# Moving the variance arithmetic of three layer normalisations from VectorE to GpSimd in a four-stage graph network kernel

## The chip, the cores and the metric

The kernel runs on one core of a Trainium2 chip. The metric is the device time of one execution in microseconds (us). Within the core five engines work side by side: PE (TensorE, matrix products), DVE (VectorE), ACT (ScalarE), POOL (GpSimd) and SP, which here only issues transfers. Each engine runs its own instructions strictly in the order in which they stand; the engines wait for each other through counters (semaphores).

## The reference, cut to what matters

The input is 64 graphs of 128 nodes with 128 features each, and a 128 x 128 adjacency matrix for each graph. Four layers follow each other, and each ends in a residual sum and a layer normalisation without gain or bias:

```python
def _layernorm(x, axis=-1, eps=1e-05):
    m = jnp.mean(x, axis=axis, keepdims=True)
    v = jnp.var(x, axis=axis, keepdims=True)
    return (x - m) / jnp.sqrt(v + eps)
...
x = _layernorm(x + _L0_gnn_ref(x, adj, ...))   # attention with softmax over the neighbours
x = _layernorm(x + _L1_gnn_ref(x, adj, ...))   # three rounds of messages, each through a GRU cell
x = _layernorm(x + _L2_gnn_ref(x, adj, ...))   # attention with softmax, then ELU
x = _layernorm(x + _L3_gnn_ref(x, adj, ...))   # sigmoid edge weights from products of features
```

The change touches the first three of these normalisations: how `v + eps` is put together from partial sums.

## The kernel before, in words

Four graphs form a group of 512 columns (`GB = 4`, `NG = 16` groups), and two groups form a pair; a stage works through `PAIRS = 8` pairs in a software pipeline. A "round" here is one step of that pipeline: every engine does its part for several pairs at once, each a few rounds behind the one before. In this text a pair's number is written p, from 0 to 7. All data stay in SBUF between the stages. There is no scheduler: the order on each engine is that of the code, and the rounds are partly unrolled and partly loops (`Fori`).

The stages are: loading the input; the first attention (`G0` semaphores); the GRU stage (`GR`), with the second normalisation (`L1`) laid into its last third; the second attention (`G2`); and the last stage (`L3`), whose first rounds overlap with the last rounds of the second attention.

One normalisation of a pair goes like this, with the lines of the profile in brackets:

- DVE takes `bn_stats` of each of the 8 graphs of a pair (L912, in the GRU stage L1113). That gives for the even and the odd half of a row a mean and a sum of squared deviations, in the small tile `stats`.
- DVE combines the halves in four small operations on 8 or 16 columns: the difference of the means (L917, tile `mdif`), the sums (L918, `msum`), the square of the difference times P/4 (`ln_square`, reported on the helper line L902, tile `mdif2`, which the trace prints as `mdif`), and their total with eps (`ln_total`, L902, tile `pvar`). The increment of `agg` tells POOL.
- POOL's `ln_rstd` raises the variance to the power -1/2 (L1226, `ipow`), scales it twice (L1228, L1229) and makes the shift (L1231).
- The rows are scaled and shifted into `X`: by DVE in the two attention stages (`ln_norm`, L938, 8 operations of 128 columns for a pair), by ACT in the GRU stage (L830).

What stands around this on the engines:

- First attention. DVE in a round: maximum of the scaled and unscaled scores (L1008), row maxima (L1012), `rden` and `nmx` (L1015, L1018), `ln_norm` of the pair two rounds back (L938), the residual sum `Y` (the stt at L902), `ln_stats`. POOL in a round: two sums into `HT` (L1238), two differences into `NP` (L1243), which wait for ACT's copies of the normalised rows, then `ln_rstd`. ACT takes its copies of `X` (L635, NP<-X) behind the eight exponentials (L707) of the round, which wait for `nmx`.
- GRU stage. POOL makes for each group `d` (L1253) and `z*d` (L1256); DVE adds that into `HT` (L1081), then the message remainder (L1086), the remainder of the state (L1091), the gate products (L902, L1099), and in the normalising rounds the residual sum (L1110) and `bn_stats` (L1113). `ln_rstd` stands on POOL between the two `gru_round` calls of a loop iteration, ahead of the next L1253.
- Second attention. DVE: L1040, L1044, `ln_norm` (L938), L1054 (input of ELU, semaphore `neg`), L1061 (residual sum), L1067, L1070, `ln_stats`. POOL: L1277 (waits for `neg`), L1281 (two each of 512 columns), then `ln_rstd`.
- In the rounds where the last stage overlaps, DVE has L1161 and L1151 of that stage behind `ln_stats`.

Of the kernel before, what the change touches and what calls it, by code (L numbers as in the profile page):

```python
# [5 lines left out]
F32 = mybir.dt.float32  # L6
# [5 lines left out]
ALU = mybir.AluOpType  # L12
# [33 lines left out]
def graph_kernel(nc, x, adj, W0, a0, wl, w_ih, w_hh, b_ih, b_hh, W2, a2, k0, k1, k2, k3, bias3, out):  # L46
    with ExitStack() as ctx:
        def sb(name, shape, dt):
            return ctx.enter_context(nc.sbuf_tensor(name, shape, dt))
# [4 lines left out]
        def sems(stage, names):  # L54
            return {n: sem(f"{stage}_{n}") for n in names.split()}
# [123 lines left out]
        NLAST = KINDS + 1  # L179
        TAIL = " y bn part sqr agg pw rstd shift norm tr"  # L180
        I = sems("in", "a1 z0 z2 cat kt kev tr xth xtl")
        G0 = sems("g0", "e wh pt pv small leaky gmx nmx exp ptev whev rden xh xl tev ht" + TAIL)
        GR = sems("gr", "kq q rg zg hn gi r z qh ql hh hl t1 t2 n d zd h")
        L1 = sems("l1", "sum xt ztf" + TAIL)
        G2 = sems("g2", "e wh pt pv small leaky gmx exp ptev whev rden ht ru neg eu relu res" + TAIL)
        L3 = sems("l3", "g e c small lk al pv xb xc" + TAIL)
        L3["xc"] = s_out

# [711 lines left out]
        def _(eng):  # L900
# [26 lines left out]
                stt(pvar[:, h, :], msum[:, h, :, 1], P * EPS, mdif2[:, h, :], ALU.add, ALU.add).then_inc(S["agg"], 1)  # L927

            def ln_stats(S, p, h):
                for part in (ln_sums, ln_parts, ln_square, ln_total):  # L930
                    part(S, p, h)

            def ln_norm(S, i):
                eng.wait_ge(S["shift"], at(i))
# [5 lines left out]
                    last.then_inc(S["norm"], 1)  # L940

            credit(eng, I, "a1 z2 kev xtl")
            credit(eng, G0, "leaky gmx nmx rden y bn part sqr agg norm")
            credit(eng, GR, "t1 t2 h ql hl")
            credit(eng, L1, "y bn part sqr agg")
            credit(eng, G2, "leaky gmx rden whev neg y bn part sqr agg norm")
            credit(eng, L3, "g c lk y bn part sqr agg")
            eng.sem_inc(GR["hl"], NG)

# [153 lines left out]
            def norm_step(p, h, u, live):  # L1103
                if live(0):
                    g = p * 2 + u
                    if not live(1) and u == 0:
                        eng.wait_ge(G0["norm"], ALL)
                    eng.wait_ge(L1["sum"], at(g))

                    tt(HT[:, g, :], PS[:, 2, :], flat(X[:, g]), ALU.add).then_inc(L1["y"], 1)  # L1110
                    eng.wait_ge(L1["y"], at(g))
                    for b in range(GB):
                        last = eng.bn_stats(stats[:, h, u * GB + b, :], HT[:, g, cols(b)])  # L1113
                    if u:
                        last.then_inc(L1["bn"], 1)
                        for step in (ln_parts, ln_square, ln_total):
                            step(L1, p, h)

            eng.wait_ge(I["tr"], ALL)
            pipelined(eng, PAIRS, 3, first_attention, gru_first(gru_round))  # L1120
# [80 lines left out]
        def _(eng):  # L1201
# [12 lines left out]
            for m, v in ((idf, 1.0), (idh, 1.0), (maskI, MASKED)):  # L1214
                eng.affine_select(out=m[:], in_=m[:], compare_op=ALU.not_equal, fill=v, base=0,
                                  pattern=[[-1, P]], channel_multiplier=1).then_inc(s_id, 1)
            credit(eng, G0, "pw rstd shift xl ht")
            credit(eng, GR, "d zd")
            credit(eng, L1, "pw rstd shift")
            credit(eng, G2, "pw rstd shift relu res")  # L1220
            credit(eng, L3, "xb pw rstd shift")


            def ln_rstd(S, p, h):
                eng.wait_ge(S["agg"], at(p))
                tt(ipow[:, h, :], pvar[:, h, :], half[:], ALU.pow).then_inc(S["pw"], 1)  # L1226
                eng.wait_ge(S["pw"], at(p))
# [101 lines left out]
```

## Time and profile before

| | |
|---|---|
| median of 3 runs | 587.95 us (585.05 to 588.31) |
| the profiled execution | 588.45 us, of which the span of the instructions is 586.4 us |
| DVE, PE, ACT, POOL busy | 80%, 80%, 73%, 54% of the span |
| mean TensorE clock granted | 0.91 of full speed |
| first attention | about 56 to 152 us of the span |
| GRU stage | about 152 to 411 us, normalisations from about 314 |
| second attention | about 411 to 528 us, overlapping the last stage from about 503 |

A row of a timeline gives the start of an instruction in us from the span's start, its duration, the engine, the line, the operation, what it writes and reads, how many instructions were merged, and in brackets how long the engine had been idle before it and what ended that. Merged rows of one line run back to back; the duration is then that of all of them. Neighbouring instructions of one engine overlap by some 0.1 us in these records.

### The profile page before, as it was taken

The page shows a single profiled execution, that of the slowest core. Times are in us where ns is not written, and L with a number is a line of the kernel's source. Part 1 is how long each engine was busy: PE and PEld are TensorE (multiplying, and loading weights), DVE is VectorE, ACT ScalarE, POOL GpSimd, SP SyncE. Part 2 cuts the span into 40 slices and gives each one's busy share as a digit, 9 for nine tenths or more (in the row PEclk, how much of TensorE's full clock was granted, in tenths as well). Part 3 has the DMA queues.
Part 4 walks back from the last instruction along what each step waited for, and adds up shares of the span by engine and source line. Part 5 has one row for each costly group of instructions (what it writes and reads, how often), then busy time and mean ns, then how long its engine had stood idle before and what let it go on. Part 6 is the DMA issues. An engine that isn't in the chain of part 4 may idle for free.

```text
span 586.4 us, 11462 instructions
## 1 busy us (share of the span) xinstructions
PE 467.1 (80%) x3195; PEld 320.1 (55%) x3195; DVE 472.0 (80%) x1094; ACT 425.7 (73%) x990; POOL 317.7 (54%) x320
## 2 busy tenths in 40 slices
PE   1677998975689999999999899864999786665762
PEld 1555777763345555555455455433788675555651
DVE  2992999998469888888889988872269999889882
ACT  3884897883468888677667599887498888535884
POOL 1000166566266666656666567772057767756772
PEclk9977998977899999999999899975899999779885
DMA  8940000000012332233220000000000000001233
GB/s 224 296 109 1 2 1 3 1 0 0 1 37 54 61 64 54 56 66 59 54 54 18 0 2 2 1 1 1 2 1 2 1 1 1 1 0 37 73 94 89
DMA packets 62734, 22.33 MB, mean 38 GB/s; under 512 B 36576, under 2 KB 62688, under 8 KB 62688
## 3 DMA queue, kind: packets, MB, share of 16 engines
q1 hardware_dynamic: 61200, 21.05, 15.8%
q10 hardware_dynamic: 1488, 0.72, 0.5%
q8 instruction: 22, 0.36, 0.3%
q14 instruction: 24, 0.20, 0.1%
HBM read 9.18 MB, written 4.19 MB: 23 GB/s over the span
## 4 chain that ended last, share of the span: by engine, by line
PE 33%; DVE 31%; POOL 10%; issue 7%; ACT 6%; DVEq 1%; POOLq 0%; ACTq 0%
PE PS L331 33%; DVE X L938 7%; POOL ipow L1226 6%; DVE stats L912 5%; DVE WK L902 3%; ACT WK L851 2%; DVE WK L1061 2%; DVE mdif L902 2%; ACT TP L635 2%; DVE mdif L917 2%; POOL WK L1256 1%; POOL WK L1253 1%; DVE HT L1081 1%; DVE gmx L1012 1%; DVE stats L1113 1%
## 5 line engine op out<-in xcount | busy, mean ns | idle before, releaser
L331 PE MATMUL PS<-TP,HW 128*128 (+1 forms) x432 | 111.8, 387 | 12.2 <-DVE WK L902 11.0
L1226 POOL TENSOR_TENSOR ipow<-pvar,half 128x8 f32<-128x8 f32 x32 | 56.7, 1772 | 111.6 <-DVE pvar L902 111.5
L331 PE MATMUL PS<-WK,CW 128*128 128x512 f16 x432 | 110.9, 384 | 0.0
L635 ACT ACTIVATE WK<-PS 128x512 f32<-128x512 f32 (+1 forms) x144 | 77.7, 589 | 21.5 <-PE PS L331 16.5
L1253 POOL TENSOR_TENSOR WK<-HT,WK 128x512 f32<-128x512 f32 x48 | 61.9, 1289 | 57.9 <-ACT WK L783 54.5
L1256 POOL TENSOR_TENSOR WK<-WK 128x512 f32<-128x512 f32 x48 | 74.5, 1552 | 3.8
L1091 DVE TENSOR_TENSOR TP<-HT,TP (+1 forms) x48 | 57.7, 1203 | 20.1 <-ACT TP L635 19.0
L331 PEld LDWEIGHTS PS<-WK,CW 128*128 128x128 f16 (+1 forms) x432 | 42.9, 99 | 52.9 <-issue 3.3
L331 PEld LDWEIGHTS PS<-TP,HW 128*128 128x128 f16 x432 | 40.9, 99 | 53.9 <-issue 11.9
L804 ACT ACTIVATE WK<-PS,brz 128x512 f32<-128x512 f32 x48 | 32.8, 683 | 33.7 <-PE PS L331 33.7
L1277 POOL TENSOR_TENSOR WK<-WK 128x512 f32<-128x512 f32 x16 | 28.5, 1799 | 43.9 <-DVE WK L1054 43.9
L938 DVE TENSOR_SCALAR X<-WK,rstd,shift 128x128 f32<-128x128 f32 (+1 forms) x128 | 45.9, 430 | 7.1 <-POOL shift L1231 6.7
L341 PE MATMUL PS<-idf,X 128*128 128x128 f32 x192 | 36.9, 334 | 18.0 <-ACT X L830 10.4
L1081 DVE TENSOR_TENSOR HT<-WK 128x512 f32 (+1 forms) x48 | 34.9, 727 | 12.2 <-POOL WK L1256 12.0
L635 ACT ACTIVATE TP<-HT (+1 forms) x48 | 30.2, 628 | 16.5 <-DVE HT L1081 15.7
L331 PE MATMUL PS<-WK 128*128 128x128 f32 x256 | 37.7, 308 | 5.0 <-ACT WK L635 5.0
L341 PEld LDWEIGHTS PS<-idf,X 128*128 128x128 f32 x192 | 27.3, 171 | 23.9 <-ACT X L830 16.2
L912 DVE BATCH_NORM_STATS2 stats<-WK 128x6 f32<-128x128 f32 x192 | 38.9, 273 | 0.0
L331 PEld LDWEIGHTS PS<-WK 128*128 128x128 f32 x256 | 34.7, 218 | 7.5 <-ACT WK L635 7.4
L902 DVE SCALAR_TENSOR_TENSOR WK<-PS,bhn,WK 128x512 f32<-128x512 f32 x48 | 35.5, 739 | 2.5 <-ACT WK L792 2.5
L635 ACT ACTIVATE TP<-PS 128x512 f16<-128x512 f32 (+3 forms) x48 | 33.7, 735 | 4.4 <-PE PS L341 4.0
L792 ACT ACTIVATE WK<-PS,brz 128x512 f32<-128x512 f32 x48 | 32.7, 682 | 5.3 <-PE PS L331 3.7
(128 smaller groups left out, 1081.3 us busy)
## 6 DMA issues: line engine op xcount, KB each, us to landing
WK<-in_adj_dram SPq DMA_DIRECT2D x16, 256.0 KB, 5.3
X<-in_x_dram SPq DMA_DIRECT2D x16, 256.0 KB, 5.4
out_dram<-WK SPq DMA_DIRECT2D x16, 256.0 KB, 2.3
NP<-TP SPq DMA_TRANSPOSE x32, 3.0
NP<-in_L_gnn_w_ih_dram ACTq DMA_DIRECT2D x1, 192.0 KB, 4.4
NP<-in_L_gnn_w_hh_dram ACTq DMA_DIRECT2D x1, 192.0 KB, 6.2
NP<-in_L_gnn_weight_dram ACTq DMA_DIRECT2D x1, 192.0 KB, 7.3
NP<-in_L_gnn_W_dram ACTq DMA_DIRECT2D x2, 64.0 KB, 3.0
```

The costliest lines, as they stand in the source:

```text
L331: return eng.matmul(o, lhsT, rhs, start=start, stop=stop, skip_group_check=True)
L341: last = eng.transpose(PS[:, bank, cols(b)], slot[:, cols(b)], idf[:])
L635: return eng.activation(o, i, ACT.Copy, scale=scale)
L804: eng.activation(WK[:, 4 + u, :], PS[:, 5, :], ACT.Sigmoid, bias=brz[:, 1:2], scale=1.0 / WS).then_inc(GR["z"], 1)
L902: return eng.scalar_tensor_tensor(out=o, in0=a, scalar=s, in1=b, op0=op0, op1=op1)
L912: last = eng.bn_stats(stats[:, h, u * GB + b, :], ln_slots(S, h)[1][u][:, cols(b)])
L938: last = eng.tensor_scalar(X[:, i * 2 + u, b, :], Y[0][u][:, cols(b)], rstd[:, 0, k:k + 1], shift[:, 0, k:k + 1], ALU.mult, ALU.add)
L1081: tt(HT[:, g, :], WK[:, 6 + u, :], WK[:, 10 + u, :], ALU.add).then_inc(GR["h"], 1)
L1091: tt(TP[:, g, 1, :], HT[:, g, :], TP[:, g, 0, :], ALU.subtract).then_inc(GR["hl"], 1)
L1226: tt(ipow[:, h, :], pvar[:, h, :], half[:], ALU.pow).then_inc(S["pw"], 1)
L1253: tt(WK[:, 10 + u, :], HT[:, g, :], WK[:, 6 + u, :], ALU.subtract).then_inc(GR["d"], 1)
L1256: tt(WK[:, 10 + u, :], WK[:, 10 + u, :], WK[:, 4 + u, :], ALU.mult).then_inc(GR["zd"], 1)
```

## The change

DVE keeps only `bn_stats` in the normalisations of the first attention, the GRU stage and the second attention. POOL does the combining in six operations (`ln_parts`) at the head of its `ln_rstd`. These are two-operand operations, so the factor P/4 and the constant P*EPS become a product and a sum with two new constant tiles, `quart` and `epsp`. Each step that reads what another wrote waits for that one's semaphore. The last stage's normalisation stays as it was.

```diff
+        epsp = sb("epsp", [P, 2 * GB], F32)
+        quart = sb("quart", [P, 2 * GB], F32)
...
             def ln_stats(S, p, h):
-                for part in (ln_sums, ln_parts, ln_square, ln_total):
-                    part(S, p, h)
+                ln_sums(S, p, h)
+                if not (S in (G0, L1, G2)):
+                    for part in (ln_parts, ln_square, ln_total):
+                        part(S, p, h)
...
                         last = eng.bn_stats(stats[:, h, u * GB + b, :], HT[:, g, cols(b)])
                     if u:
                         last.then_inc(L1["bn"], 1)
-                        for step in (ln_parts, ln_square, ln_total):
-                            step(L1, p, h)
...
+            eng.memset(epsp[:], P * EPS)
+            eng.memset(quart[:], P / 4.0)
...
+            def ln_parts(S, p, h):
+                eng.wait_ge(S["bn"], at(p))
+                tt(mdif[:, h, :], stats[:, h, :, 1], stats[:, h, :, 4], ALU.subtract).then_inc(S["part"], 1)
+                tt(msum[:, h], stats[:, h, :, 1:3], stats[:, h, :, 4:6], ALU.add).then_inc(S["sum2"], 1)
+                eng.wait_ge(S["part"], at(p))
+                tt(mdif2[:, h, :], mdif[:, h, :], mdif[:, h, :], ALU.mult).then_inc(S["sqr"], 1)
+                eng.wait_ge(S["sum2"], at(p))
+                tt(pvar[:, h, :], msum[:, h, :, 1], epsp[:], ALU.add).then_inc(S["eps"], 1)
+                eng.wait_ge(S["sqr"], at(p))
+                tt(mdif2[:, h, :], mdif2[:, h, :], quart[:], ALU.mult).then_inc(S["qrt"], 1)
+                eng.wait_ge(S["qrt"], at(p))
+                eng.wait_ge(S["eps"], at(p))
+                tt(pvar[:, h, :], pvar[:, h, :], mdif2[:, h, :], ALU.add).then_inc(S["agg"], 1)
+
             def ln_rstd(S, p, h):
+                if S in (G0, L1, G2):
+                    ln_parts(S, p, h)
                 eng.wait_ge(S["agg"], at(p))
                 tt(ipow[:, h, :], pvar[:, h, :], half[:], ALU.pow).then_inc(S["pw"], 1)
```

On POOL, in the second attention, this stands in a row before (`WK` and `X` of 512 columns are the ELU and residual steps):

```order
L1281 TENSOR_TENSOR X<-WK,X 128x512 x2
L1226 TENSOR_TENSOR ipow<-pvar,half 128x8
L1228 TENSOR_TENSOR nrstd<-ipow,nroot 128x8
L1229 TENSOR_TENSOR rstd<-ipow,rootp 128x8
L1231 TENSOR_TENSOR shift<-msum,nrstd 128x8
L1277 TENSOR_TENSOR WK<-WK 128x512 x2
```

And at the same place now:

```order
L1301 TENSOR_TENSOR X<-WK,X 128x512 x2
L1230 TENSOR_TENSOR mdif<-stats 128x8
L1231 TENSOR_TENSOR msum<-stats 128x16
L1233 TENSOR_TENSOR mdif<-mdif 128x8
L1235 TENSOR_TENSOR pvar<-msum,epsp 128x8
L1237 TENSOR_TENSOR mdif<-mdif,quart 128x8
L1240 TENSOR_TENSOR pvar<-pvar,mdif 128x8
L1246 TENSOR_TENSOR ipow<-pvar,half 128x8
L1248 TENSOR_TENSOR nrstd<-ipow,nroot 128x8
L1249 TENSOR_TENSOR rstd<-ipow,rootp 128x8
L1251 TENSOR_TENSOR shift<-msum,nrstd 128x8
L1297 TENSOR_TENSOR WK<-WK 128x512 x2
```

Six rows came in ahead of the power; nothing else on POOL moved, there or in the other stages. (The lines of the changed file are 2 to 20 higher.)

On DVE, in a normalising round of the GRU stage, this stands in a row before, from the residual sum to the state of the next group:

```order
L1110 TENSOR_TENSOR HT<-PS,X 128x512
L1113 BN_STATS stats<-HT 128x6 x4
L917 TENSOR_TENSOR mdif<-stats 128x8
L918 TENSOR_TENSOR msum<-stats 128x16
L902 SCALAR_TENSOR_TENSOR mdif<-mdif 128x8
L902 SCALAR_TENSOR_TENSOR pvar<-msum,mdif 128x8
L1081 TENSOR_TENSOR HT<-WK 128x512
L1086 TENSOR_TENSOR WK<-PS,WK 128x512
L1091 TENSOR_TENSOR TP<-HT,TP 128x512
```

And now:

```order
L1114 TENSOR_TENSOR HT<-PS,X 128x512
L1117 BN_STATS stats<-HT 128x6 x4
L1085 TENSOR_TENSOR HT<-WK 128x512
L1090 TENSOR_TENSOR WK<-PS,WK 128x512
L1095 TENSOR_TENSOR TP<-HT,TP 128x512
```

Four rows left, so that the addition into `HT` follows the statistics at once. At the end of a round of either attention the same four left DVE behind `bn_stats`.

## Rows read from the trace of the kernel before

**Rows 1.** Page, part 4: the chain that ended last, by engine.

```profile
PE 33%; DVE 31%; POOL 10%; issue 7%; ACT 6%; DVEq 1%; POOLq 0%; ACTq 0%
```

**Rows 2.** Page, part 5: count, busy and mean, idle before and its releaser.

```profile
L1226 POOL TENSOR_TENSOR ipow<-pvar,half 128x8 f32<-128x8 f32 x32 | 56.7, 1772 | 111.6 <-DVE pvar L902 111.5
```

**Rows 3.** Timeline, a round of the first attention (p=3); columns as described above.

```profile
96.60 0.27 DVE L912 BATCH_NORM_STATS2 stats<-WK 128x6 f32<-128x128 f32 x1
...
97.64 1.65 POOL L1226 TENSOR_TENSOR ipow<-pvar,half 128x8 f32<-128x8 f32 x1 [0.91 <-DVE pvar L902]
...
99.37 0.20 POOL L1228 TENSOR_TENSOR nrstd<-ipow,nroot 128x8 f32<-128x8 f32 x1
99.53 0.20 POOL L1229 TENSOR_TENSOR rstd<-ipow,rootp 128x8 f32<-128x8 f32 x1
99.81 0.20 POOL L1231 TENSOR_TENSOR shift<-msum,nrstd 128x8 f32<-128x8 f32 x1
99.97 2.26 POOL L1238 TENSOR_TENSOR HT<-TP  x2
...
100.11 1.03 DVE L1018 TENSOR_SCALAR nmx<-gmx 128x8 f32<-128x8 f32 x1
101.06 3.04 DVE L938 TENSOR_SCALAR X<-WK,rstd,shift 128x128 f32 x8
...
101.58 0.39 ACT L707 ACTIVATE WK<-WK,nmx 128x128 f32<-128x128 f32 x1
```

**Rows 4.** Timeline, POOL, the next round (p=4), after its shift.

```profile
111.33 2.26 POOL L1238 TENSOR_TENSOR HT<-TP  x2 [0.46 <-issue]
```

**Rows 5.** Timeline, first attention, a drained round (p=6).

```profile
133.04 2.26 POOL L1238 TENSOR_TENSOR HT<-TP 128x512 f32<-128x512 f16 x2
133.12 4.78 DVE L938 TENSOR_SCALAR X<-WK,rstd,shift 128x128 f32<-128x128 f32 x8 [2.26 <-POOL shift L1231]
135.93 0.63 ACT L635 ACTIVATE NP<-X 128x512 f16<-128x512 f32 x1 [4.04 <-DVE X L938]
136.64 1.17 POOL L1243 TENSOR_TENSOR NP<-X,NP 128x512 f16<-128x512 f32 x1 [1.34 <-ACT NP L635]
```

**Rows 6.** Timeline, a normalising round of the GRU stage (p=3).

```profile
359.78 0.28 DVE L1113 BATCH_NORM_STATS2 stats<-HT 128x6 f32<-128x128 f32 x1
...
360.66 0.68 DVE L1081 TENSOR_TENSOR HT<-WK 128x512 f32<-128x512 f32 x1
360.82 2.02 POOL L1226 TENSOR_TENSOR ipow<-pvar,half 128x8 f32<-128x8 f32 x1 [2.54 <-DVE pvar L902]
...
362.04 0.69 DVE L1091 TENSOR_TENSOR TP<-HT,TP 128x512 f16<-128x512 f32 x1
...
366.61 0.69 DVE L1081 TENSOR_TENSOR HT<-WK 128x512 f32<-128x512 f32 x1 [0.98 <-POOL WK L1256]
```

**Rows 7.** Timeline, ACT, at the end of the GRU stage (p=6).

```profile
394.81 0.63 ACT L635 ACTIVATE TP<-HT 128x512 f16<-128x512 f32 x1 [1.22 <-DVE HT L1081]
```

**Rows 8.** Timeline, a round of the second attention (p=1).

```profile
453.28 2.51 POOL L1281 TENSOR_TENSOR X<-WK,X 128x512 f32<-128x512 f32 x2
453.80 0.77 DVE L917 TENSOR_TENSOR mdif<-stats 128x8 f32<-128x8 f32 x1
...
456.09 1.65 POOL L1226 TENSOR_TENSOR ipow<-pvar,half 128x8 f32<-128x8 f32 x1 [0.31 <-DVE pvar L902]
...
457.13 1.27 DVE L1044 TENSOR_REDUCE gmx<-WK 128x4 f32<-128x512 f32 x2
...
458.49 0.34 DVE L938 TENSOR_SCALAR X<-WK,rstd,shift 128x128 f32<-128x128 f32 x1
```

**Rows 9.** Timeline, DVE, second attention, p=4.

```profile
491.61 1.29 DVE L1040 TENSOR_TENSOR WK<-PS,WK 128x512 f32<-128x512 f32 x2 [0.94 <-issue]
```

**Rows 10.** Timeline, DVE, second attention over the last stage, p=5.

```profile
505.75 0.35 DVE L938 TENSOR_SCALAR X<-WK,rstd,shift 128x128 f32<-128x128 f32 x1 [1.86 <-POOL shift L1231]
```

**Rows 11.** Timeline, the same stretch, p=7.

```profile
524.66 0.88 DVE L1161 TENSOR_SCALAR WK<-HT,kcol 128x512 f32<-128x512 f32 x2
```

More of the change, by code:

```diff
@@ L181, in graph_kernel @@
         I = sems("in", "a1 z0 z2 cat kt kev tr xth xtl")
-        G0 = sems("g0", "e wh pt pv small leaky gmx nmx exp ptev whev rden xh xl tev ht" + TAIL)
+        G0 = sems("g0", "e wh pt pv small leaky gmx nmx exp ptev whev rden xh xl tev ht sum2 eps qrt" + TAIL)
         GR = sems("gr", "kq q rg zg hn gi r z qh ql hh hl t1 t2 n d zd h")
-        L1 = sems("l1", "sum xt ztf" + TAIL)
-        G2 = sems("g2", "e wh pt pv small leaky gmx exp ptev whev rden ht ru neg eu relu res" + TAIL)
+        L1 = sems("l1", "sum xt ztf sum2 eps qrt" + TAIL)
+        G2 = sems("g2", "e wh pt pv small leaky gmx exp ptev whev rden ht ru neg eu relu res sum2 eps qrt" + TAIL)
         L3 = sems("l3", "g e c small lk al pv xb xc" + TAIL)
@@ L942, in _ @@
             credit(eng, I, "a1 z2 kev xtl")
-            credit(eng, G0, "leaky gmx nmx rden y bn part sqr agg norm")
+            credit(eng, G0, "leaky gmx nmx rden y bn norm")
             credit(eng, GR, "t1 t2 h ql hl")
-            credit(eng, L1, "y bn part sqr agg")
-            credit(eng, G2, "leaky gmx rden whev neg y bn part sqr agg norm")
+            credit(eng, L1, "y bn")
+            credit(eng, G2, "leaky gmx rden whev neg y bn norm")
             credit(eng, L3, "g c lk y bn part sqr agg")
@@ L1216, in _ @@
                                   pattern=[[-1, P]], channel_multiplier=1).then_inc(s_id, 1)
-            credit(eng, G0, "pw rstd shift xl ht")
+            credit(eng, G0, "part sum2 sqr eps qrt agg pw rstd shift xl ht")
             credit(eng, GR, "d zd")
-            credit(eng, L1, "pw rstd shift")
-            credit(eng, G2, "pw rstd shift relu res")
+            credit(eng, L1, "part sum2 sqr eps qrt agg pw rstd shift")
+            credit(eng, G2, "part sum2 sqr eps qrt agg pw rstd shift relu res")
             credit(eng, L3, "xb pw rstd shift")
+            def ln_parts(S, p, h):
[11 more added lines that the diff above has]
+                tt(pvar[:, h, :], pvar[:, h, :], mdif2[:, h, :], ALU.add).then_inc(S["agg"], 1)
             def ln_rstd(S, p, h):
+                if S in (G0, L1, G2):
+                    ln_parts(S, p, h)
                 eng.wait_ge(S["agg"], at(p))
```

## The prediction

> **What bounds the kernel now.** I read the chain of waits first, then POOL's groups, then one round of each stage in the timeline. By busy time VectorE (DVE) looks like the bound (80% in the table) and POOL like the engine with room (54%). The chain says otherwise where it matters: 10% of the span in it is POOL [rows 1], and POOL stood idle 111.5 us ahead of its 32 powers, waiting for DVE's variance [rows 2]. DVE's statistics and POOL's power are links of one chain; what counts is the time from the end of `bn_stats` to the end of POOL's shift.
>
> First attention (p=3) [rows 3]. Call the end of `bn_stats` T0: 96.60 + 0.27 = 96.87. The power starts at 97.64, T0 + 0.77, and the shift ends at 100.01, T0 + 3.14. POOL goes straight into L1238 (99.97, 2.26 for two). DVE's `nmx`, a tiny operation, is held from 100.11 until the first L1238 is done (1.03 us), and the first of the eight normalisations until the second is done: the eight end at 104.10, 4.09 after the shift. So already now the round hangs on POOL: T0, shift, two sums, norms, residual, next T0.
>
> GRU stage (p=3) [rows 6]. T0 = 360.06, power at 360.82; it took 2.02 instead of 1.65 [rows 3], since L1081, which reads two SBUF tiles, began 0.16 ahead of it. Behind `ln_rstd` POOL makes the product that L1081 waits for: DVE idle 0.98, at 366.61. DVE's work then leads to the next T0. The ring is closed through POOL.
>
> Second attention (p=1) [rows 8]. L1281 holds POOL from 453.28 to 455.79; DVE's L917 took 0.77 under it; the power came 0.31 after it, and DVE's norm starts at 458.49, while L1044 ended at 458.40: both are ready together. Ring: norm, L1054, L1277, L1281, power, shift, norm.
>
> **What the change removes.** 24 of the 32 normalisations lose four DVE operations. In the open they are 0.7 of the 0.77 us before the power [rows 3]; in the second attention about 2 us, as they are held by POOL. I give the removal nothing of its own: DVE reaches its next wait for the shift sooner and stands there longer (0 as long as the shift is late; its value appears only if the shift comes earlier than now).
>
> **What it adds.** Six operations of 8 or 16 columns on POOL. None is in the trace; the nearest rows are L1228, L1229, L1231 [rows 3]: 0.20 us each, 0.16 from start to start when the next needs nothing, 0.28 (0.20 + 0.08) when it waits for the one before. Laid out from the first start: difference 0, sums 0.16, square 0.32, eps 0.48, quarter 0.64 (the square ended at 0.52, plus 0.08: ready), total at 0.64 + 0.28 = 0.92, power at 1.20. Bounds: 6 x 0.16 = 0.96 and 6 x 0.28 = 1.68. I take 1.20. With 0.07 for the signal from DVE, the power is at T0 + 1.27, 0.50 later than now, where POOL is free at T0.
>
> First attention: eight pairs.
> - p=0: DVE reaches its first norms without a wait, 0.6 after the shift; nothing.
> - p=1, 3, 5: shift 0.50 later. DVE now has `nmx` behind it and waits with the first norm, which slips between the two sums as in [rows 5]: that saves one norm, 0.25. Net +0.26 each, 0.8.
> - p=2, 4: POOL's first sum is 0.2 to 0.46 late there for the loop's own instructions [rows 4]; a norm or two pass first. +0.2 each, 0.4.
> - p=6, 7: +0.5 each, 1.0. Together 2.2.
> - A new collision. In p=6 the eight norms took 4.78 [rows 5]: after the fourth, ACT copied the first group (135.93), and POOL's L1243 came at 136.64 and held the last norm for 1.0. In p=3 this didn't happen, since ACT was still in its exponentials, which wait for the held `nmx`. With `nmx` free at about T0 + 2.7, ACT's eight, 0.39 each [rows 3], are done by T0 + 5.9, and the fourth norm ends at T0 + 3.64 + 2.8 = 6.4: ACT is free, as in p=6. +1.0 for p=1, 3, 5, and half a chance for p=2 and 4: 4.0 (bounds 0 and 5).
>
> GRU stage: L1081 now starts 0.09 before T0 and reads two SBUF tiles for 0.6, so the first POOL step meets what the power meets now, +0.37 [rows 6]. L1091 (1.38 behind L1081) falls onto the total or the power: from 0 to 0.2 more. With the 0.50 that is 0.85 for each of five pairs (0, 2 to 5), whose ring is through POOL; 4.3. Pair 1 lies where PE is the chain: 0.5. Pair 6: ACT waits for L1081 [rows 7], which comes 0.65 sooner; -0.65. Pair 7, nothing beside it: +0.5. Together 4.6 (at 0.50 throughout: 2.7).
>
> The SBUF — State Buffer page of the Trainium skill (Who interferes with whom) says that a DVE instruction with two SBUF inputs and a GpSimd instruction that reads SBUF shut each other out for the whole instruction. The trace agrees on L917 (0.77), but not in size here: the power lost 0.37 where the rule would give 0.52 (to L1081's end), and L1091 took 0.69, as short as L1081's 0.68, in the middle of the power [rows 6]. By the rule the GRU term would be 0.7 higher.
>
> Second attention: p=0 +0.5. p=1 to 3: POOL is busy until after T0, and only 0.31 of waiting goes against 1.16 of steps (they start 0.04 before L1281's end): +0.86 each, 2.6. p=4: DVE stood 0.94 at a branch ahead of L1040 [rows 9], which now passes sooner; 0. p=5 and 6, over the last stage, idle for the shift now [rows 10]: 0.9 each. p=7: L1161 (two of 0.44, reading and writing SBUF) starts right behind `bn_stats` and meets the first step [rows 11]: half of one, 0.2, on the 0.5: +0.7. Together 5.6.
>
> **Sum.** 6.2 + 4.6 + 5.6 = 16.4 on the profiled execution's 588.45: 604.9. That execution was 0.5 above the median of the runs (587.95), so 604.5.
>
> The Perfetto Trace Analysis page of the Trainium skill (Optimizing Scalar/DVE Operations) warns that moving work from DVE to GpSimd might not help, as the two share a port; [rows 8] agree: 0.77 for an operation on 8 columns.
>
> **The rivals.**
> - A, the length alone: the six steps cost 1.20, but no new meeting at the port. For it: both meetings hang on 0.1 us. Against: they are seen in [rows 5, 6]. 2.2 + 2.7 + 5.3 = 10.2: 598.
> - B, dear steps: every one waits for the one before, 1.68. For it: five of six carry a wait. Against: L1228 to L1229 at 0.16. +0.48 in 20 exposed rounds, 9.6: 614.
> - C, not slower: the norms get to the port before POOL's sums. In the first attention DVE now stands ready when the shift comes; if the sums lose, the eight norms end 2.1 after the shift instead of 4.09 or, for p=6 and 7, 4.8. Less the 0.50: -1.5 in five rounds and -2.2 in two, -11.9, against 4.6 + 5.6: 586.5, no change. It decides at 0.08 us: L1238 starts that much ahead of the norm now [rows 5] and would have to start after it. For it: L1238 came 0.46 late in p=4 [rows 4]. Against: in p=6 POOL also broke into a running row of norms.
> - D, VectorE is the bound after all: the removed time comes back, 16 x 0.7 and 8 x 1.5, 23: 565. Against: DVE idles for the shift or POOL's product in [rows 5, 6, 10].
> - E, the change does not bite (the waits hide six steps as they hid four): 588. Against: 0.77 is the whole slack.
>
> **How the numbers follow.** Forecast 0.57, A 0.22, B 0.10, C 0.05, D 0.02, E 0.04. Forecast, A and B are slower: 0.89. Within 0.5% (2.9 us, about what a measurement of this kernel can tell from nothing) lie C and E: 0.09. Faster 0.02. Cheapest steps (-0.24 in 20 rounds) on A give 593, the dearest on the forecast 614; I leave the ends of both out: 595 to 611.
>
> **What would show it.** POOL's power at T0 + 1.27 in the first attention, and 1.2 after L1281 in the second, with DVE idle for the shift by 3 us there; the first POOL step at about 0.57 in the GRU stage; `nmx` no longer held near 1.0; eight norms of p=3 at about 4.8. Wrong would be: steps under 0.12 apart (less than A), the power no later than T0 + 0.8 (E), norms of 2.1 us under a waiting L1238 (C), or DVE without a wait for the shift (D).

## The result: slower by 3.6%, where the misses of two steps partly cancel

The changed kernel takes 608.04 us (median of 4 runs, 607.07 to 608.15), the kernel before 586.70 (4 runs, 585.05 to 588.31). The ratio is 1.0358, with a 95% interval of 1.0324 to 1.0392: 21 us more. Forecast were 604.5 us in a range of 595 to 611. The profiled execution of the changed kernel took 607.07 us (span 605.3), that of before 588.45 (586.4): 18.6 us lie between the two traces (18.9 between the spans), and that is what the sums below must explain. Forecast were 16.4.

Page of the changed kernel, the lines that answer to [rows 1] and [rows 2], and those of DVE's normalisation and addition into `HT`:

```profile
PE 475.0 (78%) x3195; PEld 324.3 (54%) x3195; DVE 455.2 (75%) x998; ACT 427.5 (71%) x990; POOL 345.9 (57%) x466
...
PE 33%; POOL 22%; DVE 19%; ACT 7%; issue 7%; DVEq 0%; POOLq 0%; ACTq 0%
...
L942 DVE TENSOR_SCALAR X<-WK,rstd,shift 128x128 f32<-128x128 f32 (+1 forms) x128 | 50.9, 469 | 35.5 <-POOL shift L1251 35.5
...
L1230 POOL TENSOR_TENSOR mdif<-stats 128x8 f32<-128x8 f32 x24 | 8.0, 333 | 100.4 <-DVE stats L914 78.4
L1246 POOL TENSOR_TENSOR ipow<-pvar,half 128x8 f32<-128x8 f32 x32 | 54.0, 1687 | 9.9 <-DVE pvar L904 8.0
...
L1085 DVE TENSOR_TENSOR HT<-WK 128x512 f32 (+1 forms) x48 | 38.0, 791 | 19.2 <-POOL WK L1276 19.1
```

DVE has 96 instructions and 17 us less to do, and the kernel is 21 us longer. The chain tells why: POOL's share went from 10% to 22% [rows 1], DVE's from 31% to 19%. The idle time that stood ahead of the power (111.6 us, [rows 2]) now stands ahead of the first of the six steps (100.4), and DVE waits 35.5 us for the shift. What was taken off DVE came back there as waiting.

**First attention, p=3**, the round of [rows 3]. Timeline of the changed kernel:

```profile
100.95 0.21 POOL L1230 TENSOR_TENSOR mdif<-stats 128x8 f32<-128x8 f32 x1 [1.37 <-DVE stats L914]
...
101.89 0.20 POOL L1240 TENSOR_TENSOR pvar<-pvar,mdif 128x8 f32<-128x8 f32 x1
102.17 1.65 POOL L1246 TENSOR_TENSOR ipow<-pvar,half 128x8 f32<-128x8 f32 x1
...
104.34 0.20 POOL L1251 TENSOR_TENSOR shift<-msum,nrstd 128x8 f32<-128x8 f32 x1
...
108.43 2.28 POOL L1263 TENSOR_TENSOR NP<-X,NP  x2 [1.68 <-ACT NP L637]
...
103.28 0.17 DVE L1022 TENSOR_SCALAR nmx<-gmx 128x8 f32<-128x8 f32 x1
104.57 3.81 DVE L942 TENSOR_SCALAR X<-WK,rstd,shift 128x128 f32 x8 [1.12 <-POOL shift L1251]
...
107.51 0.63 ACT L637 ACTIVATE NP<-X  x1 [0.84 <-DVE X L942]
```

T0 (end of `bn_stats`) is 100.86. The power starts at T0 + 1.31, the row from the first step to the power takes 1.22 (I had 1.20), and `nmx` is free (0.17 instead of 1.03). The eight norms take 3.81, not the 4.8 that I had expected with the new collision: ACT's copy ends at 108.14 and POOL's difference begins at 108.43, when the last norm (ending 108.38) is over. In the drained round p=6 it is as before [rows 5]:

```profile
140.96 0.63 ACT L637 ACTIVATE NP<-X 128x512 f16<-128x512 f32 x1 [5.51 <-DVE X L942]
...
141.67 1.17 POOL L1263 TENSOR_TENSOR NP<-X,NP 128x512 f16<-128x512 f32 x1 [1.34 <-ACT NP L637]
...
138.15 4.77 DVE L942 TENSOR_SCALAR X<-WK,rstd,shift 128x128 f32<-128x128 f32 x8 [3.60 <-POOL shift L1251]
```

There POOL begins 0.08 behind the end of the copy, in the loop's rounds 0.29; and the copy itself ends 3.57 after the row's start in p=3 and 3.44 in p=6. Only one new round has the collision, p=1, which like p=6 and 7 lies outside the loop.

**GRU stage**, the stretch from p=2 to p=4 [rows 6]; POOL, DVE, ACT, PE. "Behind p=2" means between T0 of p=2 and T0 of p=3:

```profile
361.18 1.26 POOL L1273 TENSOR_TENSOR WK<-HT,WK 128x512 f32<-128x512 f32 x1
...
367.64 0.58 POOL L1230 TENSOR_TENSOR mdif<-stats 128x8 f32<-128x8 f32 x1 [3.52 <-DVE stats L1117]
...
369.23 2.04 POOL L1246 TENSOR_TENSOR ipow<-pvar,half 128x8 f32<-128x8 f32 x1
...
376.27 1.27 POOL L1273 TENSOR_TENSOR WK<-HT,WK 128x512 f32<-128x512 f32 x1 [1.08 <-ACT WK L785]
...
361.26 1.74 DVE L1085 TENSOR_TENSOR HT<-WK 128x512 f32<-128x512 f32 x1 [2.37 <-POOL WK L1276]
...
375.22 0.69 DVE L1085 TENSOR_TENSOR HT<-WK 128x512 f32<-128x512 f32 x1 [1.61 <-POOL WK L1276]
376.61 1.48 DVE L1095 TENSOR_TENSOR TP<-HT,TP 128x512 f16<-128x512 f32 x1
...
359.40 0.73 ACT L785 ACTIVATE WK<-WK,bcol 128x512 f32<-128x512 f32 x1
...
375.28 0.71 ACT L785 ACTIVATE WK<-WK,bcol 128x512 f32<-128x512 f32 x1
...
365.48 2.72 PE L333 MATMUL PS<-TP,HW 128*128 128x512 f16 x6 [3.03 <-DVE WK L904]
```

The first step takes 0.58 instead of 0.21, as forecast. The shift ends at T0 + 4.48 in most rounds, against 3.52 before: 0.96 later. New are two things that I had not seen. Behind p=0, 2, 4 and 5 DVE's addition into `HT` takes 1.74 instead of 0.69, since POOL's next L1273 began 0.08 ahead of it: its operand from ACT (L785, 359.40 + 0.73) was there before POOL had ended the product before (361.18). And behind p=0, 2 and 4 PE, which then stood idle for 3.0 to 3.8 us, runs six matmuls in 2.72 instead of 1.46, at the lower of the clock's two levels (granted 0.50 of full speed from 365.5 to 368.2, so 1.2 GHz). In the next round (behind p=1 and 3) ACT's L785 is late (375.28), POOL waits 1.08 for it, and the addition takes 0.69.

**Second attention, p=1** [rows 8]:

```profile
467.22 2.51 POOL L1301 TENSOR_TENSOR X<-WK,X 128x512 f32<-128x512 f32 x2
469.69 0.21 POOL L1230 TENSOR_TENSOR mdif<-stats 128x8 f32<-128x8 f32 x1
...
470.92 1.65 POOL L1246 TENSOR_TENSOR ipow<-pvar,half 128x8 f32<-128x8 f32 x1
...
473.32 0.86 DVE L942 TENSOR_SCALAR X<-WK,rstd,shift 128x128 f32<-128x128 f32 x3 [3.22 <-POOL shift L1251]
```

Exactly the forecast: steps from 0.04 ahead of L1301's end, the power 1.19 behind that end instead of 0.30, DVE idle 3.22 for the shift.

The distance from one T0 to the next (us), from the same rows of each round, with some experiments told below:

| first attention | p0-1 | 1-2 | 2-3 | 3-4 | 4-5 | 5-6 | 6-7 |
|---|---|---|---|---|---|---|---|
| before | 9.51 | 11.11 | 11.11 | 10.86 | 11.36 | 10.86 | 11.56 |
| changed | 10.12 | 12.41 | 11.40 | 11.14 | 11.31 | 11.14 | 12.09 |
| e5, no cut-in | 9.50 | 11.45 | 11.40 | 11.13 | 11.31 | 11.12 | 11.14 |
| e6, before, sums late | 9.52 | 9.21 | 10.22 | 10.09 | 10.61 | 10.08 | 9.82 |

| GRU stage | p0-1 | 1-2 | 2-3 | 3-4 | 4-5 | 5-6 | 6-7 |
|---|---|---|---|---|---|---|---|
| before | 12.62 | 12.23 | 11.82 | 11.81 | 11.55 | 10.06 | 8.25 |
| changed | 13.55 | 13.16 | 13.63 | 13.42 | 13.54 | 12.07 | 8.15 |
| e9, product late | 12.92 | 13.41 | 12.90 | 13.38 | 12.91 | 11.30 | 7.87 |
| e10, before, both waits | 11.97 | 12.22 | 11.95 | 12.22 | 11.96 | 10.34 | 8.24 |
| e11, changed, both waits | 12.91 | 13.18 | 12.92 | 13.18 | 12.91 | 11.31 | 7.87 |
| e12, two more steps | 14.12 | 13.36 | 14.06 | 13.31 | 14.06 | 11.61 | 8.15 |

| second attention | p0-1 | 1-2 | 2-3 | 3-4 | 4-5 | 5-6 | 6-7 |
|---|---|---|---|---|---|---|---|
| before | 10.00 | 11.56 | 11.55 | 11.56 | 12.39 | 10.49 | 12.73 |
| changed | 10.54 | 12.43 | 12.42 | 12.43 | 12.42 | 11.51 | 13.98 |

Changed minus before, with the 0.53 by which the shift of p=7 is later: 3.2 in the first attention (p0-1 left out, below), 9.7 in the GRU stage. In the second attention the shift of p=7 is 6.1 later than the stage's beginning accounts for. Sum 19.0. The stretches outside these distances differ too, and cancel: in the changed kernel's trace the first T0 is 1.8 later and p0-1 0.6 longer, the way from the first attention into the GRU stage is 1.7 shorter, and what follows the last shift is 0.8 shorter.

The 1.7 are the clock's. These are PE's first matmuls of the GRU stage in the trace of before (first two rows) and in the changed kernel's:

```profile
152.14 1.68 PE L331 MATMUL PS<-TP,HW 128*128 128x512 f16 x6 [2.57 <-DVE WK L902]
153.61 2.77 PE L331 MATMUL PS<-WK,CW 128*128 128x512 f16 x6
...
157.70 1.46 PE L333 MATMUL PS<-TP,HW 128*128 128x512 f16 x6 [2.76 <-DVE WK L904]
158.99 1.46 PE L333 MATMUL PS<-WK,CW 128*128 128x512 f16 x6
```

With the low level there (granted 0.50 from 153.7 to 156.2), the stage's first addition into `HT` came 19.9 behind the shift of p=7, with the full clock 18.2. It is not the change's: e3 and e12 have 19.9 too, e1 and e2 18.2.

### The profile page after: what moved, and what is told of

Its sections match the earlier page's. It is cut to its first block, busy times and chain, and to the rows that moved or that the text cites. A ratio compares the mean times of both kernels' runs of the same rounds, so it can differ in the third digit from the quotient of the medians.

```text
span 605.3 us, 11545 instructions
## 1 busy us (share of the span) xinstructions
PE 475.0 (78%) x3195; PEld 324.3 (54%) x3195; DVE 455.2 (75%) x998; ACT 427.5 (71%) x990; POOL 345.9 (57%) x466
## 4 chain that ended last, share of the span: by engine, by line
PE 33%; POOL 22%; DVE 19%; ACT 7%; issue 7%; DVEq 0%; POOLq 0%; ACTq 0%
PE PS L333 33%; POOL ipow L1246 7%; DVE X L942 7%; POOL WK L1297 4%; DVE stats L914 3%; DVE WK L904 3%; POOL X L1301 3%; ACT WK L853 2%; DVE HT L1085 1%; ACT TP L637 1%; ACT X L832 1%; POOL pvar L1240 1%; POOL WK L1276 1%; POOL mdif L1230 1%; POOL WK L1273 1%
## 5 line engine op out<-in xcount | busy, mean ns | idle before, releaser
L333 PE MATMUL PS<-TP,HW 128*128 (+1 forms) x432 | 115.2, 396 | 14.7 <-DVE WK L904 13.3
L333 PE MATMUL PS<-WK,CW 128*128 128x512 f16 x432 | 113.3, 391 | 0.0
L1273 POOL TENSOR_TENSOR WK<-HT,WK 128x512 f32<-128x512 f32 x48 | 61.3, 1276 | 57.1 <-ACT WK L785 54.7
L942 DVE TENSOR_SCALAR X<-WK,rstd,shift 128x128 f32<-128x128 f32 (+1 forms) x128 | 50.9, 469 | 35.5 <-POOL shift L1251 35.5
L1095 DVE TENSOR_TENSOR TP<-HT,TP (+1 forms) x48 | 57.8, 1204 | 20.4 <-ACT TP L637 19.5
L1230 POOL TENSOR_TENSOR mdif<-stats 128x8 f32<-128x8 f32 x24 | 8.0, 333 | 100.4 <-DVE stats L914 78.4
L1246 POOL TENSOR_TENSOR ipow<-pvar,half 128x8 f32<-128x8 f32 x32 | 54.0, 1687 | 9.9 <-DVE pvar L904 8.0
L806 ACT ACTIVATE WK<-PS,brz 128x512 f32<-128x512 f32 x48 | 32.8, 684 | 33.1 <-PE PS L333 33.0
L1085 DVE TENSOR_TENSOR HT<-WK 128x512 f32 (+1 forms) x48 | 38.0, 791 | 19.2 <-POOL WK L1276 19.1
L333 PE MATMUL PS<-WK 128*128 128x128 f32 x256 | 39.5, 318 | 10.8 <-ACT WK L637 10.8
L637 ACT ACTIVATE TP<-HT (+1 forms) x48 | 30.2, 628 | 20.5 <-DVE HT L1085 19.3
L333 PEld LDWEIGHTS PS<-WK 128*128 128x128 f32 x256 | 36.5, 227 | 13.2 <-ACT WK L637 13.2
L904 DVE SCALAR_TENSOR_TENSOR WK<-PS,bhn,WK 128x512 f32<-128x512 f32 x48 | 35.5, 740 | 3.0 <-ACT WK L794 2.8
```

Source lines behind the costliest of these rows:

```text
L333: return eng.matmul(o, lhsT, rhs, start=start, stop=stop, skip_group_check=True)
L637: return eng.activation(o, i, ACT.Copy, scale=scale)
L904: return eng.scalar_tensor_tensor(out=o, in0=a, scalar=s, in1=b, op0=op0, op1=op1)
L942: last = eng.tensor_scalar(X[:, i * 2 + u, b, :], Y[0][u][:, cols(b)], rstd[:, 0, k:k + 1], shift[:, 0, k:k + 1], ALU.mult, ALU.add)
L1085: tt(HT[:, g, :], WK[:, 6 + u, :], WK[:, 10 + u, :], ALU.add).then_inc(GR["h"], 1)
L1095: tt(TP[:, g, 1, :], HT[:, g, :], TP[:, g, 0, :], ALU.subtract).then_inc(GR["hl"], 1)
```

## The experiments

All times are medians; each ratio is to runs of the kernel before on the same chip.

### e1, e2, e3: one stage at a time

Each has the new `ln_parts` on POOL in one stage only (`G0` in e1, `L1` in e2, `G2` in e3); the other two keep the four operations on DVE. The line of e1:

```diff
-                if S in (G0, L1, G2):
+                if any(S is m for m in (G0, )):
                     ln_parts(S, p, h)
```

> Only the first attention's normalisations move to POOL. Theory (length of the six steps plus one collision of POOL's difference with the last norm, for pair 1 alone): +3.2 us on the kernel before (0.5%). The forecast as it stood, with the collision in four rounds: +6.2 us (1.1%). If the start of the kernel (data loading), which lay 1.9 us later in the changed kernel's profile, has to do with the move: above 4 us. In the trace the eight norms take about 4.8 us for pairs 1, 6 and 7 and 3.8 to 3.9 for pairs 2 to 5.

> Only the normalisations of the GRU stage move to POOL. Theory (longer waits of PE let its clock fall, and the next twelve matmuls of 512 columns take 5.5 us instead of 2.9): about +9.7 us (1.7%), with PE waits of 3 us or more in at least two rounds of the normalising part, each followed by six matmuls in 2.7 us. Rival (only the steps and their two meetings with VectorE at the port): +4.6 us (0.8%), no such stretch.

> Only the second attention's normalisations move to POOL. Theory: +5.6 to +6.1 us (1.0%), 0.87 us in each of pairs 1 to 4, the fourth's given back at the branch. If the removed VectorE work were worth something: under +3 us.

Measured: 590.19 us, 1.0066 (1.0043 to 1.0089); 595.86, 1.0174 (1.0132 to 1.0216); 593.37, 1.0109 (1.0082 to 1.0136). By the ratios that is +3.9, +10.2 and +6.4 us on 587, by the medians +3.3, +9.0 and +6.5; the intervals leave 1.4 to 2.5 us open on each. The stages add up (20.5 of 21, or 18.7 of 21.3), and nothing shows that they reach into each other. My terms were 6.2, 4.6 and 5.6: the third holds, the first is too dear, the second has about half of what the stage costs. That e2 came near the 9.7 of its theory was luck, as e4 shows.

### e4: does the lower clock cost the GRU rounds?

```diff
                         last.then_inc(GR["q"], 1)
+                    if norm_part and u == 0 and live(0):
+                        eng.wait_ge(GR["ql"], at(j * 2, 1))
+                        for _ in range(8):
+                            mm(PS[:, 1, :], idh[:], A1[:, (j % PAIRS) * 2, :])
```

> The changed kernel, with eight matmuls of 512 columns whose product nobody reads put into PE's wait ahead of the first gate of each normalising round of the GRU stage (into the bank of a message that is already read). Theory of the clock: the waits of 3 to 3.7 us are broken, the twelve matmuls behind them are back at 2.9 us, and the kernel gains 3 to 7 us on the changed one (+14 to +18 us on the kernel before) though PE has 14 us more of matmuls to issue at full clock. Rival (the wait, not the clock, is what costs): no gain, or up to 5 us lost to the added work.

Measured: 611.75 us, 1.0431 (1.0394 to 1.0468), 4 us slower than the changed kernel. Its timeline, PE, POOL and DVE of one round:

```profile
355.89 1.46 PE L333 MATMUL PS<-TP,HW 128*128 128x512 f16 x6 [1.75 <-DVE WK L908]
...
351.58 1.27 POOL L1277 TENSOR_TENSOR WK<-HT,WK 128x512 f32<-128x512 f32 x1
...
351.66 1.74 DVE L1089 TENSOR_TENSOR HT<-WK 128x512 f32<-128x512 f32 x1 [2.89 <-POOL WK L1280]
```

The clock did stay full, in all rounds but the last (behind p=4), and nothing was gained: now all six additions take 1.74, and their starts are 13.5 to 14.1 apart. Of the 4 us, 1.3 lie in the distances of this stage and some 2 ahead of its first T0, where the added matmuls stand as well. So the lower clock is not what made these rounds long, and the theory behind this run fell. The trace of e2 says the same: p0-1, with a wait of 3.75 and six matmuls at the low level, is 13.56 long, and p2-3, with 2.98 and all at full clock, 13.57:

```profile
360.98 1.46 PE L333 MATMUL PS<-TP,HW 128*128 128x512 f16 x6 [2.98 <-DVE WK L904]
```

Left as a suspect was the meeting at the port: a POOL operation and one of DVE that both read SBUF run at the same time, and one of them is held.

The traces also show why the meeting comes and goes. In the changed kernel, e2 and e4, where PE kept its full clock ahead of a round, ACT's L785 ends 4.2 to 6.4 us behind T0, before POOL is done with its first product (T0 + 7.1 to 7.7), and POOL starts without a wait, onto DVE. Behind p=1 and 3 of the changed kernel, after a stretch at the low level, L785 ends at T0 + 8.2 and 8.4, POOL waits for it and meets nobody. So a meeting makes PE wait, the wait can bring the low clock, and the low clock can spare the next round the meeting. e2 shows it both ways: behind p=2 the clock stayed full, and p=3 met again. It does not always hold: behind p=5 of the changed kernel and behind p=3 of e5, both after a stretch at the low level, L785 ended at T0 + 6.4 and 6.9, and the addition took 1.74. In the kernel before, POOL waited 0.27 to 1.01 there in every round but the first, in which L783 ended at T0 + 4.83 and L1081 took 1.74. The rows of that first round, and POOL's wait in [rows 6]:

```profile
329.62 1.27 POOL L1253 TENSOR_TENSOR WK<-HT,WK 128x512 f32<-128x512 f32 x1
329.69 1.74 DVE L1081 TENSOR_TENSOR HT<-WK 128x512 f32<-128x512 f32 x1 [0.73 <-POOL WK L1256]
...
367.15 1.28 POOL L1253 TENSOR_TENSOR WK<-HT,WK 128x512 f32<-128x512 f32 x1 [0.57 <-ACT WK L783]
```

### e9: take the meeting away

`behind` is 1 in the normalising rounds and 2 elsewhere:

```diff
-                    eng.wait_ge(GR["h"], at(t, 2))
+                    eng.wait_ge(GR["h"], at(t, behind if u else 2))
                     tt(WK[:, 10 + u, :], HT[:, g, :], WK[:, 6 + u, :], ALU.subtract)
```

> The changed kernel; in the normalising rounds of the GRU stage alone, POOL's difference of the second group (L1273, u=1) also waits until DVE has added the first group's product into HT (L1085, u=0). Nothing is left out. Theory (the six steps make POOL late, so that its next L1273 starts 0.08 us ahead of L1085 and holds it, 1.73 instead of 0.69 us, four times in the trace after): L1085 is back at 0.69 in every normalising round, rounds that showed 1.73 become 1.0 shorter less what POOL's later product gives back, -2 to -4 us, about 605. Rival (the rounds are long because TensorE's granted clock falls, six matmuls of 128x512 in 2.72 instead of 1.46): the rounds keep their period of 13.5 whatever L1085 takes, 608, with the low-clock stretches still there.

Measured: 604.92 us, 1.0282 (1.0230 to 1.0334): 3.1 us less than the changed kernel by the medians, 4.5 by the ratios, whose intervals just overlap. The distances show it free of that scatter.

```profile
361.07 0.69 DVE L1085 TENSOR_TENSOR HT<-WK 128x512 f32<-128x512 f32 x1 [2.38 <-POOL WK L1276]
...
362.02 1.26 POOL L1273 TENSOR_TENSOR WK<-HT,WK 128x512 f32<-128x512 f32 x1 [0.98 <-DVE HT L1085]
...
364.64 1.46 PE L333 MATMUL PS<-TP,HW 128*128 128x512 f16 x6 [2.31 <-DVE WK L904]
```

All additions take 0.69, though POOL starts 0.98 later for it. The four rounds that held one at 1.74 are 0.6 to 0.8 shorter (13.55 to 12.92, 13.63 to 12.90, 13.54 to 12.91, 12.07 to 11.30); the other two are 13.41 and 13.38, where they were 13.16 and 13.42. One of e9's rounds still fell to the low clock (p3-4, six matmuls in 2.72), and is as long as its like without it (p1-2, 13.41). Its removal saves less than the meeting's 1.05, since L1095 now takes 1.38 instead of 0.98. What is left over the kernel before is 6.4 in the seven distances, unevenly (from -0.4 to 1.6), as the added wait has a price of its own; e10 and e11 below part the two.

### e5: no cut-in of the difference

```diff
                         eng.wait_ge(G0["xh"], at(g))
+                        if u == 0:
+                            eng.wait_ge(G0["norm"], at(g, -1))
                         tt(NP[:, g, 1, :], flat(X[:, g]), NP[:, g, 0, :], ALU.subtract)
```

> The changed kernel; in the first attention POOL's difference NP<-X,NP of the first group (L1263) also waits until both groups of the pair are normalised, so that it can no longer start in the middle of the row of eight. Nothing is left out. In the trace after only p=1, 6 and 7 have the eight at 4.78, the loop's rounds p=2 to 5 have 3.81 to 3.92. Theory: 3.8 in p=1, 6, 7, one us less in each, and nothing in p=2 to 5: -2 to -3 us, 605 to 606. Rival (my prediction's term: the cut-in costs 4.0 over p=1 to 5 besides p=6, 7): -6, 602. A third: what DVE gains there it waits for POOL's difference later, 0: 608.

Measured: 605.02 us, 1.0303 (1.0250 to 1.0356): -3.0 by the medians, which the intervals alone would not tell from nothing. In the trace the distances p1-2 and p6-7 are 0.96 and 0.95 shorter, all from p2 to p6 the same within 0.02 (table), and the eight norms of p=7, behind its shift, take 3.81 instead of 4.78: 2.9 together. The collision costs 0.96 where it happens, as I had put it, but among the rounds to which I had added it it happens only in p=1. The distance p0-1 is 9.50 here, as in e1, and 10.11 in e2, whose first attention is that of the kernel before. So the 0.61 by which the changed kernel's trace shows it longer is its execution's own and not the change's.

### e6, e7: the sums behind the norms

The wait of e5, and the same for the first of POOL's two sums; e6 on the kernel before, e7 on the changed one:

```diff
                         eng.wait_ge(G0["tev"], at(g))
+                        if u == 0 and live(2):
+                            eng.wait_ge(G0["norm"], at((i - 2) * 2 + 1))
                         tt(HT[:, g, :], TP[:, g, 0, :], TP[:, g, 1, :], ALU.add)
```

> The kernel before; in the first attention POOL's two sums (L1238) and its first difference (L1243) wait until DVE has made both groups' normalisations of the round, so that neither holds DVE at the port. Nothing is left out. Theory (POOL's sums hold DVE: the eight are 3.0 to 4.8 us with them and would be 2.1 without; the shift is on the path): the eight take 2.1, the round is 0.9 to 2 shorter, less what POOL gives back by being late for the next round's residual: -4 to -9 us, 578 to 583. Rival (POOL, now with 4.5 us of sums and differences behind the norms and ahead of its power, is the one who is late; in the loop it ended 1 us ahead of the statistics): 0 or slower, 587 to 592.

> The changed kernel with the same waits as the run before: POOL's two sums (L1258) and first difference (L1263) of the first attention wait until both groups are normalised. Nothing is left out. If the port is what costs, it gains what that run gains on the kernel before, and a little more, since the cut-in of L1263 goes with it: 600 to 604. Rival (POOL is full, having six steps more): POOL's idle time ahead of the first of its six steps in these rounds goes to 0, and the run is at 608 or above.

Measured: e6 578.60 us, 0.9839 (0.9788 to 0.9891), **faster than both kernels**; e7 599.60, 1.0209 (1.0156 to 1.0262). Timeline of e6, p=3:

```profile
99.50 0.20 POOL L1231 TENSOR_TENSOR shift<-msum,nrstd 128x8 f32<-128x8 f32 x1
102.21 2.27 POOL L1240 TENSOR_TENSOR HT<-TP  x2 [2.51 <-DVE X L938]
104.44 2.27 POOL L1247 TENSOR_TENSOR NP<-X,NP  x2
...
99.81 0.17 DVE L1018 TENSOR_SCALAR nmx<-gmx 128x8 f32<-128x8 f32 x1
99.89 2.14 DVE L938 TENSOR_SCALAR X<-WK,rstd,shift 128x128 f32 x8
...
105.68 1.07 DVE L917 TENSOR_TENSOR mdif<-stats 128x8 f32<-128x8 f32 x1
```

POOL gives way for 2.51 us, and the eight norms take 2.14 instead of 3.04 plus a held `nmx` [rows 3]. The price is there too: POOL's sums and differences now end behind T0 and hold L917 for 1.07, so the power comes at T0 + 1.6 to 1.8 in p=2 to 7. Net gain 0.8 to 1.9 a round from p1-2 on, 6.8 in the distances less 0.8 at the last shift, and 2.6 more in the norms of p=7, which end 2.18 behind it instead of 4.82. These operations of POOL cost DVE something at either place; on the norms they cost more than ahead of the power. e7's 8.4 us (608.04 to 599.60) are a little more than its 600 to 604 allowed.

### e11, e10: both waits together

> The changed kernel with the sums and the difference of the first attention behind the row of norms, and the second product of the normalising GRU rounds behind the first group's addition: all three meetings at the port that the runs so far could remove. Nothing is left out. Theory (the two gains are at different places and add up, 8.4 and 3.0): 596.5. What is then left against the kernel before with the same waits (578.6) is the length of the row alone, 18 us. Rival (the shorter first attention or the fuller clock changes the GRU stage): 600 or more.

> The kernel before with both waits: sums and difference of the first attention behind the norms, and the second product of the normalising GRU rounds behind the first group's addition. Nothing is left out. In the kernel before L1081 is held once only (1.74 in the first of these rounds), so theory: the gain of the first wait, 578.6, and -0.5 to +0.5 for the second: 578 to 579. Rival (the second wait delays the second product by 0.2 in every round, whose ring is through POOL): 580.

Measured: e11 (changed kernel, waits of e7 and e9) 595.98 us, 1.0135 (1.0087 to 1.0184); e10 (kernel before, the same) 579.20, 0.9838 (0.9791 to 0.9885). On the changed kernel the gains add up. On the kernel before the second wait brings nothing, as its L1081 was held once only; its GRU distances are 0.6 longer in sum. With these meetings removed on both sides the change still costs 3.0% (1.0135 against 0.9838), 17.4 us, or 16.8 by the medians. In the GRU stage this is the length of the row laid bare (table): e11's first six distances are 0.94 to 0.97 longer than e10's, each by the 0.97 by which the shift is later (T0 + 4.49 against 3.52), and the last is 0.37 shorter. The meeting of the first step with L1085 is still in that 0.97.

### e12: the length by itself

```diff
-            eng.memset(quart[:], P / 4.0)
+            eng.memset(quart[:], (P / 4.0) ** (1.0 / 3.0))
...
                 eng.wait_ge(S["qrt"], at(p))
+                tt(mdif2[:, h, :], mdif2[:, h, :], quart[:], ALU.mult).then_inc(S["qra"], 1)
+                eng.wait_ge(S["qra"], at(p))
+                tt(mdif2[:, h, :], mdif2[:, h, :], quart[:], ALU.mult).then_inc(S["qrb"], 1)
+                eng.wait_ge(S["qrb"], at(p))
```

> The changed kernel with two more small steps in POOL's row of six: the factor P/4 is multiplied in as three equal factors, one after the other, each waiting for the one before. The result is the same. Theory (it is the length of the row that costs, wherever the shift is waited for: 0.28 for a step that waits for the one before, so 0.56 for each of the 8 + 8 + 8 normalisations, less p=4 of the second attention, whose slack at a branch is there, and p=0 of the first): 22 x 0.56 = 12.3 us, about 620. Rival (the length lies largely under other work, and what costs is that the six steps meet DVE at the port): the meetings move by 0.56 and some go, 605 to 612.

Measured: 616.35 us, 1.0482 (1.0432 to 1.0532), 7 to 8 us over the changed kernel instead of 12.3, and above the rival's 605 to 612. Three rows of p=3:

```profile
103.59 0.21 POOL L1237 TENSOR_TENSOR mdif<-mdif,quart 128x8 f32<-128x8 f32 x1
103.88 0.20 POOL L1239 TENSOR_TENSOR mdif<-mdif,quart 128x8 f32<-128x8 f32 x1
104.16 0.20 POOL L1241 TENSOR_TENSOR mdif<-mdif,quart 128x8 f32<-128x8 f32 x1
```

A dependent step is 0.28 to 0.29. Set beside the changed kernel's, the shifts of the first attention come 0.57 later with every pair from p=2 on (1.42 at p=1, 4.84 at p=7), and so do those of the second attention (0.56 to 0.59 for each of p=1 to 7). The GRU stage does not follow: its distances (table) go up by 0.57, 0.20, 0.43, down by 0.11, up by 0.52, down by 0.46. Behind p=1, 3 and 5 POOL's L1277 waits for ACT and begins behind DVE's addition (0.56 behind it, in p=5 0.16), which takes 0.69:

```profile
355.99 0.69 DVE L1085 TENSOR_TENSOR HT<-WK 128x512 f32<-128x512 f32 x1 [2.10 <-POOL WK L1280]
...
356.55 1.27 POOL L1277 TENSOR_TENSOR WK<-HT,WK 128x512 f32<-128x512 f32 x1 [0.59 <-ACT WK L785]
```

and L1095 stays at 0.98 behind p=1 and 3, where the changed kernel had 1.14 and 1.48. Two steps more, and one more round (p=5) is without the first kind of meeting and two (p=1, 3) without the second: in the two attentions length is price, in the GRU stage it is length and which instructions it brings together. That the smaller growth there comes from these meetings is read from the rows, not tested by itself.

## Why the prediction came out as it did

- **What bounds: right.** The removal brought nothing, as DVE's freed time became waiting for the shift (35.5 us against 7.1 before). Rival D is out, E is out (power at T0 + 1.31), and C (no norm of 2.1 under waiting sums) too.
- **Length of the row: right.** 1.22 against 1.20, the power at T0 + 1.31 against 1.27. B's 1.68 is out. e12 shows the price per step in two stages.
- **First attention without the collision: right.** Forecast 2.2; the distances p2-3 to 6-7 give 1.33, p1-2 less its 0.96 gives 0.34, the shift of p=7 0.53: 2.2. p=0 costs nothing (e5).
- **The new collision: wrong, 4.0 where 1.0 came.** Its price of 1.0 was right, its count was not: I had it in p=1, 3, 5 and half of 2 and 4. I had worked out from ACT when the copy could be made, and not compared how late POOL starts behind the copy within the loop: 0.29 instead of 0.08, and the copy itself 0.13 later in the row, so that POOL began 0.05 after the last norm was over. [Rows 4] had shown that the loop makes POOL late for its sums, and I had used that for p=2 and 4 only.
- **GRU stage: wrong, 4.6 where 9.7 came (10.2 in e2).** The terms that I had are the length of the row, and e10 and e11 show them without what I had missed: 5.9 (5.4 in the distances, 0.5 at the shift of p=7). So of the 5.1 missing, 3.8 are a third meeting at the port, L1085 under L1273, with what hangs on it; e9, whose added wait has its own price, takes away 2.8 of them. The meeting was in the trace of before, once, at 1.74 in the first normalising round, and I had looked at rounds where POOL waits for ACT ahead of L1253 (0.27 to 1.01). POOL's lateness of 1 us uses that wait up, and then POOL starts at once, on top of DVE. The other 1.3 are the length: I had credited p=6 with 0.65, where 0.37 came, had p=1 half hidden, where it costs 0.96, and took 0.85 in five rounds where the shift is 0.96 later (L1095 holds the total L1240 in every round from p=0 to 6 but p=3: 0.64 to 0.72 instead of 0.20).
- **Second attention: right, one term too small.** 6.1 against 5.6. By the distances p=0 costs 0.54 (0.5 forecast), p=1 to 3 cost 0.87 each (0.86), p=4 0.03 (0: DVE no longer stands idle at the branch), p=5 1.02 (0.9), and the shift of p=7 is 0.74 later (0.7). p=6 is the one off: 1.25 where I had 0.9; why is not shown.
- **The sums of rival A** are some 0.2 short by its own terms: 0.50 throughout gives 2.85 in the GRU stage, not 2.7, and 5.6 less the 0.2 of L1161 is 5.4, not 5.3. Its 598 stays 598.

3.0 too much and 5.1 + 0.5 too little make 2.6 too little: 16.4 forecast, 19.0 in the distances, 18.6 between the traces and 21 between the medians. The total came into the range by luck, because two misses have opposite signs, and a reader should not take from it that the steps held.

POOL's L1273 runs from 361.18 to 362.44; DVE's addition, issued at 361.26, ends at 363.00, 0.56 behind it, against the 0.69 that it takes alone: it got next to nothing done meanwhile. That is the rule of the Trainium skill's page SBUF — State Buffer (Who interferes with whom): the one that issues first has the shared port pair for the whole instruction. The trace agrees here within 0.13, while for the power, which lost 0.37 in [rows 6], it did not. By that rule the third meeting could have been foreseen, had I also seen that POOL's delay of 1 us used up its wait for ACT.

What stays open: what the low clock costs in the normalising rounds by itself (at the start of the stage it cost 1.7 us), and the 2 us between the medians (21) and the two traces (18.6), which are each of one execution. The 1.7 of low clock, which only the trace of before has at the start of the GRU stage, would account for most of these 2 us, but no run shows it.

## What to carry to other kernels

Ask of a move to an idle engine where that engine stands in the ring, not how much room it has: POOL was busy 54%, and in the two attentions each of the two added steps of e12 still cost its full 0.28 us, as the result was waited for. When an edit delays one engine by an amount, look for its waits that are shorter than the amount: there it will start without waiting, beside an instruction that it never met before. And here a wait that makes the less busy engine give way (e6) took 9 us off, where relieving the busy one added 21.

## What the runs showed of the hardware

- Six operations on 8 or 16 columns on POOL: 0.20 to 0.22 each, 0.16 from start to start, 0.28 where one waits for the one before, unchanged from one to three in a row (e12).
- An addition of 128x512 on DVE with both operands in SBUF takes 0.69 alone and 1.74 when a POOL operation of 1.27 started 0.08 ahead of it. A row of eight norms of 128x128 takes 2.14 alone (e6), 3.8 with two sums of POOL from its start (e5), 4.8 when a third operation of POOL comes at its last norm.
- Six matmuls of 128x512 take 1.46, or 2.72 after idle stretches of 2.3 (e11) to 4.3 us (e12); after 2.98 (e2) and 3.10 us (e9) they stayed at 1.46, so the length of the idle stretch alone does not decide it. In the normalising rounds its effect showed in ACT's L785, 2 us later behind p=1 and 3, and there it took a meeting away; at the start of the GRU stage it cost 1.7 us (18.2 against 19.9).
